# Expert numbers by two register loads, one-hot operands in groups of eight, and the second attention fed one pair further ahead

## The chip, the cores and the metric

The kernel runs on one core of one Trainium2 chip. The metric is device time in microseconds, from the chip's own timing of a whole launch. The span is the time from the first to the last instruction of a profiled execution. TensorE does the products, VectorE and ScalarE the elementwise work, GpSimd elementwise work and indirect DMAs, SyncE issues the plain DMAs. The engines run side by side; each works through its own queue in order, and they wait for one another through counting semaphores.

## What is computed

Two layers over 2048 tokens (32 sequences of 64) of 128 features:

```python
x = x + block_sparse_attention(layernorm(x), ctx)        # 16 heads
x = x + moe(layernorm(x))                                # 8 experts, 2 per token, a shared expert
x = x + attention(layernorm(x), ctx)                     # one head of 128
x = x + piecewise_linear_gelu_ffn(layernorm(x))          # 128 -> 512 -> 128

def moe(x):                                              # x: 2048 x 128
    scores = softmax(x @ gate_w.T)                       # 8 experts
    ids = top_k(scores, 2)                               # 2 experts for each token
    h = silu(x @ g[e].T) * (x @ u[e].T)                  # 176 wide, for the chosen experts
    out = sum over chosen e of scores[e] * (h @ down[e].T)
    shared = silu(x @ sg.T) * (x @ su.T) @ sd.T          # 352 wide
    return out + sigmoid(x @ shared_gate.T) * shared
```

## The kernel before

Tokens lie in 16 tiles of 128 (NT), taken in 8 pairs (g) or 4 quarters of four tiles (q). A product in full precision is three products of high and low parts; a low part is what is left when the high part is subtracted (low_part, line 1156, or hid_low on GpSimd, line 1743). The order of work on each engine is written out by hand, engine by engine; nothing is planned by a program. Five stages matter here.

**End of the first attention, logits** (lines 623 to 639 on TensorE). x_turn(q) turns a quarter of the normalised x, ScalarE and VectorE make its high and low parts (x_high, x_low), and logits(q) forms gate logits. x_turn(3) stands behind logits(2).

**Routing** (lines 640 to 665 on TensorE, 1468 to 1487 on VectorE). VectorE picks two experts per token, counts tokens per expert, and gives each of the 4096 picks a slot in 39 blocks (NBLK) of 128 rows, each block of one expert (route_diff to slots). To turn this into a list of token numbers per block, the table is a product: for each of the 32 groups j of picks (NPICK) VectorE writes a one-hot of the row times the token number (one_hots, one instruction per j, line 1368; eight buffers, RSLOT), and TensorE adds onehot[j] x inblk[j] into one bank (table, line 575). ids_out copies the result, and GpSimd gathers blocks by it (gather_block). VectorE's block_experts counts the expert number of each block into eb. Between these, the first half of the shared expert is done in chunks n: gate(n) and up(n) on TensorE, silus(n) and hid_high(n) on ScalarE, products(n) on VectorE, hid_low(n) on GpSimd, shared_down(n) on TensorE; keep_y(0) on ScalarE follows hid_high(3), ahead of silus(5), and waits for shared_down(2). On GpSimd hid_low(4) stands ahead of the waits for xn_out and ids_ready and of the gathers (lines 1765 to 1772).

**Expert blocks** (lines 666 to 676). In step s TensorE turns block s (block_turn), then forms gate and up of block s-1 (block_up), turns the hidden rows of s-2 (hidden_turn) and forms the down product of s-3 (block_down). block_up first loads the block's expert number from eb into a register (line 592), with a check of its bounds; the weights' columns are addressed by it. ScalarE, VectorE and SyncE finish the blocks; four gather buffers.

**Rest of the shared expert** (680 to 690; VectorE 1495 to 1502): chunks 6 to 11, on VectorE products(n), then hid_low(n-1).

**Second attention** (693 to 769 on TensorE). GpSimd gathers each pair's expert rows (gather_rows, four indirect DMAs), VectorE adds them to x and takes statistics (combine, which ends in veps), GpSimd turns veps into rstd (rstds, norm 2), VectorE normalises (normal1), TensorE turns (q1_turn), ScalarE and VectorE split (q1_high, q1_low), TensorE projects (q1_proj), and scores1, diffs1, exps1, sums1, p1_turn, values1 and add_v follow; add_v ends in the statistics of the last norm, for which GpSimd makes rstds of norm 3. In step g (attend1 on VectorE, line 1537) the order is normal1(g+2), diffs1(g+1), sums1(g), q1_low(g+2), combine(g+3), add_v(g-1). GpSimd's order is gather_rows(g), rstds(g-1, 2), rstds(g-5, 3) (lines 1775 to 1781). keep_warm are products whose result nobody reads: four twice a step from step 2 on.

The feed-forward part follows (lines 773 to 837, ff_turn first).

Of the kernel before, what the change touches and what calls it, by code (L numbers as in the profile page):

```python
# [19 lines left out]
F32 = mybir.dt.float32  # L20
# [7 lines left out]
P = 128  # L28
# [24 lines left out]
RSLOT = 8  # L53
# [72 lines left out]
def values_bank(t):  # L126
# [11 lines left out]
    cnt_set nblk_set below_set fb_set slots_set picked_set slot_set blk_set row_set inblk_set ebx_set ebn_set  # L138
# [19 lines left out]
def two_layers(nc, x_d, ctx_d, w_d, wff_d, bias_d, moe_d, down_d, route_d, const_d, out_d):  # L158
    xn_d = nc.dram_tensor("xn_rows", (NT * P, P), F32).ap()
    y_d = nc.dram_tensor("y_rows", (NBLK * P, P), F32).ap()  # L160
    with ExitStack() as ctx:
# [13 lines left out]
        down_x = sb("down_x", [P, NEXP * HX])  # L175
# [65 lines left out]
        cnt_i = sb("cnt_i", [P, 2, NEXP], I32)  # L241
# [10 lines left out]
        eb = sb("eb", [1, NBLK], I32)  # L252
# [53 lines left out]
        for name in """  # L306
            ctx_in0 ctx_in1 w_in w_rest_in const_in x_in x_rest_in raw_in0 raw_in1 down_in route_in out_done
# [6 lines left out]
            onehot_set table_done ids_ready eb_ready xn_out  # L314
# [8 lines left out]
            fxn_ready fxT_done fxT_hi fxT_lo up_done n_ready base_ready frac_ready glo_done ghi_done diff3_ready  # L323
# [19 lines left out]
        def _(sp):  # L343
# [15 lines left out]
            sp.dma_start(route[:], route_d).then_inc(S["route_in"], 16)  # L359
            sp.dma_start(down_x[:], down_d).then_inc(S["down_in"], 16)  # L360
# [22 lines left out]
        def _(pe):  # L383
# [202 lines left out]
            expert = {}  # L586

            def block_up(b):
                if b == 0:
                    pe.wait_ge(S["eb_ready"], 1)  # L590
                    pe.wait_ge(S["silu_done"], NCH_A)
                expert[b] = pe.value_load(eb[0:1, b:b + 1], min_val=0, max_val=NEXP - 1)
# [3 lines left out]
                o, cols = ps[:, b % 2, 0:GU], bass.ds(expert[b] * GU, GU)  # L596
# [14 lines left out]
            def block_down(b):  # L611
# [5 lines left out]
                for i in range(2):  # L617
                    mm = pe.matmul(ps[:, YB_BANK[b % 2], 0:P], hT_b[:, b % 2, i * P:(i + 1) * P],  # L618
                                   down_x[:, bass.ds(expert[b] * HX + i * P, P)], start=(i == 0), stop=(i == 1))
# [21 lines left out]
            pe.wait_ge(S["route_in"], 16)  # L641
            pe.wait_ge(S["down_in"], 16)
# [21 lines left out]
            shared_down(4)  # L664
            y_back(0)
# [175 lines left out]
        def _(act):  # L841
# [191 lines left out]
            def attend1(g, s, _):  # L1033
                if inside(g + 2, NPAIR):
                    q1_high(g + 2, s)
# [4 lines left out]
                if inside(g + 2, NPAIR):  # L1040
                    q1_keep(g + 2, s)
# [7 lines left out]
            q1_keep(1, 1)  # L1049
            for g in range(NPAIR - 2):  # L1050
                attend1(g, g % 2, g // 2)
# [18 lines left out]
            def ff_gelu(k):  # L1070
# [5 lines left out]
                act.activation(low[:, s, 0:m], base_i[:, s, 0:m], ACT.Gelu, scale=1 / QUANT).then_inc(S["glo_done"], 1)  # L1076
# [40 lines left out]
        def _(dve):  # L1117
# [7 lines left out]
            dve.memset(ones_f[:], 1.0)  # L1125
            dve.memset(cum[:], 0.0).then_inc(S["cum_zero"], 1)
# [156 lines left out]
            def route_first():  # L1283
                dve.wait_ge(S["route_in"], 16)
# [43 lines left out]
            def block_starts():  # L1328
                dve.wait_ge(S["pos_done"], 1)
                dve.tensor_scalar(cnt_i[:, 0], ps[:, 5, P:P + NEXP], float(P - 1), None, ALU.add).then_inc(S["route_step"], 1)  # L1330
                dve.wait_ge(S["route_step"], AT["cnt_set"])
                dve.tensor_scalar(cnt_i[:, 1], cnt_i[:, 0], 7, None, ALU.arith_shift_right).then_inc(S["route_step"], 1)
                dve.wait_ge(S["route_step"], AT["nblk_set"])
                dve.tensor_tensor(below[:], cnt_i[:, 1].unsqueeze(1).broadcast_to([P, NEXP, NEXP]), tri,
# [8 lines left out]
            def slots():  # L1343
# [14 lines left out]
                                  ALU.is_equal).then_inc(S["route_step"], 1)  # L1358

            def one_hots(lo, hi):  # L1360
                for j in range(lo, hi):
                    if j == 0:
                        dve.wait_ge(S["route_step"], AT["row_set"])
                        dve.wait_ge(S["route_step"], AT["inblk_set"])
                    if j >= RSLOT:
                        dve.wait_ge(S["table_done"], j - RSLOT + 1)
                    t = j % NT
                    dve.tensor_scalar(onehot[:, j % RSLOT], iota, row_in[:, j:j + 1], route[:, R_ID + t:R_ID + t + 1],
                                      ALU.is_equal, ALU.mult).then_inc(S["onehot_set"], 1)
# [5 lines left out]
            def block_experts():  # L1375
# [6 lines left out]
                dve.tensor_scalar(eb[:], eb_n[:], -1.0, None, ALU.add).then_inc(S["eb_ready"], 1)  # L1382
# [475 lines left out]
```

## Time and profile before

| | us |
|---|---|
| runs shown | 364.46, 370.15, 370.01 (median 370.01) |
| profiled execution | 365.84 |
| its span | 363.8 |
| mean granted clock of TensorE over the span | 0.864 |
| busy over the span: TensorE, its weight loads, VectorE, ScalarE, GpSimd | 277.4, 233.5, 265.5, 173.4, 173.8 |
| gather of a block, from issue to landing (median of 39) | 2.6 |

The profile is of one execution. Its span and about 2 us around it make the profiled execution's time. The granted clock is a share of TensorE's full 2.4 GHz: 1.0 is that level, 0.5 is 1.2 GHz. A busy share is an average over stages with different limits, so the stages are read by themselves. "Issue" as the reason of an idle time means that the engine waited for nothing that the profile shows, mostly its own queue's instructions (loads of registers, semaphores).

### The profile page before, as it was taken

To read this page: it belongs to the slowest core of one execution; us is meant where nothing else is said; L and a number is where in the kernel's file an instruction comes from. 1 tells how busy PE (TensorE), PEld (TensorE's weight loads), DVE (VectorE), ACT (ScalarE), POOL (GpSimd) and SP (SyncE) were. 2 spreads that over 40 slices of the span, in tenths; PEclk is the share of its full clock that TensorE was granted. 3 is DMA by queue.
4 is the path that set the end of the run, shared out by engine and by line. 5 is a ranking of instruction groups with operands and counts; after the bars stand their busy time and mean duration, and the time that the engine had idled before them with its cause. 6 is when DMAs were issued, how large, how long until landed. Compare 5 with 4: busy or idle time off the path is not lost. (4 is left out here: it accounts for less than half of the span.)

```text
span 363.8 us, 8456 instructions
## 1 busy us (share of the span) xinstructions
PE 277.4 (76%) x2794; PEld 233.5 (64%) x2794; DVE 265.5 (73%) x712; ACT 173.4 (48%) x383; POOL 173.8 (48%) x230
## 2 busy tenths in 40 slices
PE   6798588788887879789888999762557786487954
PEld 4798466555667748667777777442437776487854
DVE  5899769999996499725545554557678767799992
ACT  3667466665660323135545453430423225558761
POOL 3446637889872022376555540627758445340000
PEclk9889969999998568969999999996555558999998
DMA  7116100111102000013232341101111100000001
GB/s 249 44 36 225 70 2 12 52 36 49 30 2 57 4 1 0 9 43 89 72 86 78 75 78 46 37 22 37 43 36 31 30 0 2 0 4 14 31 30 43
DMA packets 14146, 16.41 MB, mean 45 GB/s; under 512 B 2288, under 2 KB 11504, under 8 KB 13984
## 3 DMA queue, kind: packets, MB, share of 16 engines
q1 hardware_dynamic: 11840, 11.33, 10.0%
q0 software_dynamic: 2272, 4.66, 5.5%
q8 instruction: 17, 0.28, 0.3%
q14 instruction: 17, 0.14, 0.1%
HBM read 11.33 MB, written 4.65 MB: 44 GB/s over the span
## 5 line engine op out<-in xcount | busy, mean ns | idle before, releaser
L1753 POOL DMA_INDIRECT arena_f<-xn_rows,ids x39 | 37.0, 950 | 25.9 <-PE ps L584 15.9
L1761 POOL DMA_INDIRECT arena_f<-y_rows,slot_u x32 | 31.0, 970 | 22.4 <-DMA y_rows<-arena_f 13.7
L1663 POOL TENSOR_TENSOR rstd<-veps,minus_half 128x2 f32<-128x2 f32 x32 | 22.9, 715 | 26.4 <-DVE veps L1145 23.4
L1416 DVE TENSOR_TENSOR arena_f<-arena_f,ps 128x176 f32<-128x176 f32 x39 | 13.2, 338 | 28.2 <-ACT arena_f L970 28.2
L1157 DVE TENSOR_TENSOR xT_lo<-ps,xT_hi 128x128 fp32r<-128x128 f32 (+1 forms) x63 | 21.5, 341 | 16.0 <-ACT xT_hi L1059 4.9
L970 ACT ACTIVATE arena_f<-ps 128x176 f32<-128x176 f32 x39 | 12.4, 317 | 26.8 <-PE ps L599 26.8
L618 PE MATMUL ps<-down_x,arena_f 128*128 x156 | 24.1, 277 | 0.1
L894 ACT COPY arena_f<-ps 128x512 f32<-128x512 f32 x32 | 17.4, 589 | 11.1 <-PE ps L454 11.1
L899 ACT ACTIVATE arena_f<-arena_f 128x1024 f32<-128x1024 f32 x16 | 16.9, 1057 | 11.9 <-DVE arena_f L1220 11.9
L597 PE MATMUL ps<-mw_hi,xT_hi 128*128 x39 | 17.0, 437 | 6.7 <-DVE arena_f L1416 4.3
L1210 DVE TENSOR_REDUCE rowmax<-ps 128x8 f32<-128x512 f32 x32 | 20.5, 681 | 1.4 <-PE ps L441 1.4
L1747 POOL TENSOR_TENSOR arena_r<-arena_f,arena_r 128x512 fp32r<-128x512 f32 x6 | 7.7, 1286 | 28.8 <-ACT arena_r L952 28.8
L1220 DVE TENSOR_TENSOR arena_f<-ps,rowmax 128x512 f32<-128x512 f32 x32 | 20.5, 681 | 1.0 <-PE ps L454 0.9
L618 PEld LDWEIGHTS ps<-down_x,arena_f 128*128 128x128 f32 x156 | 20.8, 194 | 0.3 <-issue 0.3
L454 PE MATMUL ps<-const,arena_f 128*128 128x128 f32 x128 | 19.1, 297 | 2.2 <-DVE arena_f L1220 1.7
L454 PEld LDWEIGHTS ps<-const,arena_f 128*128 128x128 f32 x128 | 15.2, 151 | 8.2 <-issue 6.0
L698 PE MATMUL ps<-const,xn 128*128 128x128 f32 x16 | 5.5, 446 | 18.7 <-DVE xn L1152 18.7
L335 PE MATMUL ps<-xT_hi,w_hi 128*128 128x256 f32 x48 | 16.2, 337 | 3.8 <-DVE xT_lo L1157 2.1
L1718 POOL TENSOR_TENSOR arena_f<-arena_f,const 128x128 f32<-128x128 f32 x32 | 14.0, 460 | 10.2 <-PE ps L471 10.0
L806 PE MATMUL ps<-wff,arena_f 128*128 128x128 f32 x128 | 18.3, 296 | 0.0
L1014 ACT CAST xT_hi<-ps 128x256 fp32r<-128x256 f32 x8 | 3.0, 373 | 31.5 <-PE ps L698 31.5
L1152 DVE TENSOR_SCALAR xn<-x,mv,rstd 128x128 f32<-128x128 f32 x32 | 16.0, 571 | 2.6 <-POOL rstd L1663 2.5
(203 smaller groups left out, 955.4 us busy)
## 6 DMA issues: line engine op xcount, KB each, us to landing
y_rows<-arena_f SPq DMA_DIRECT2D x39, 64.0 KB, 1.6
arena_f<-in_moe SPq DMA_DIRECT2D x4, 496.0 KB, 3.9
arena_f<-in_ctx SPq DMA_DIRECT2D x8, 128.0 KB, 2.4
down_x<-in_down SPq DMA_DIRECT2D x1, 1024.0 KB, 7.5
xn_rows<-xn_all SPq DMA_DIRECT2D x4, 256.0 KB, 2.3
out<-x SPq DMA_DIRECT2D x8, 128.0 KB, 1.9
x<-in_x SPq DMA_DIRECT2D x1, 768.0 KB, 6.9
arena_f<-xn_rows,ids POOLq DMA_INDIRECT x39, 2.6
```

The source lines that it names most:

```text
L454: mm = pe.transpose(ps[:, 4 + half, c * P:(c + 1) * P], prob[:, s, cc * P:(cc + 1) * P], ident)
L597: pe.matmul(o, xb_hi[:, b % 4], mw_hi[:, cols], start=True, stop=False)
L618: mm = pe.matmul(ps[:, YB_BANK[b % 2], 0:P], hT_b[:, b % 2, i * P:(i + 1) * P], down_x[:, bass.ds(expert[b] * HX + i * P, P)], start=(i == ...
L806: mm = pe.matmul(o, yq[:, k % 2, c * n + i * P:c * n + (i + 1) * P], wff[:, F_DOWN + c * P:F_DOWN + (c + 1) * P], start=False, stop=(c == ...
L894: act.copy(probT[:, s, 4 * half:4 * half + 4].rearrange("p c n -> p (c n)"), ps[:, 4 + half, :]).then_inc(S["probT_kept"], 1)
L899: act.activation(prob[:, s], prob[:, s], ACT.Exp, scale=SCALE0).then_inc(S["exp_done"], 1)
L1157: return dve.tensor_tensor(out, src, high.bitcast(F32), ALU.subtract).then_inc(S[done], 1)
L1210: dve.tensor_reduce(rowmax[:, s, 2 * half:2 * half + 2], sc, AX_X, ALU.max).then_inc(S["rowmax_ready"], 1)
L1220: dve.tensor_tensor(d, sc, m, ALU.subtract).then_inc(S["diff_ready"], 1)
L1663: pool.tensor_tensor(rstd[:, cols], veps[:, cols], minus_half[:], ALU.pow).then_inc(S[f"rstd{norm}"], 1)
L1753: pool.indirect_dma_start(xg[:, b % 4], None, xn_d, bass.IndirectOffsetOnAxis(ap=ids[:, b:b + 1], axis=0)).then_inc(S[f"xg_in{b % 4}"], 16)
L1761: pool.indirect_dma_start(y_g[:, j], None, y_d, bass.IndirectOffsetOnAxis(ap=slot_u[:, j:j + 1], axis=0)).then_inc(S[f"yg_in{g % 2}"], 16)
```

## The change

- Logits: out_proj(NT-1) and x_turn(2) go ahead of logits(0), x_turn(3) ahead of logits(2).
- Routing: one VectorE instruction makes eight one-hots (without the token number); the token number goes into inblk instead, by GpSimd (place_ids, four instructions behind hid_low(1)); table waits once per eight. One instruction of block_starts goes. On TensorE the tables go ahead of shared_down(2).
- Experts: eb holds the expert's column offset (352 times its number). block_experts on TensorE loads 40 values into registers by two loads of 20 ahead of the block loop, without the bounds check; block_up uses them. down_x is padded so that the same offset serves it (1408 KB in place of 1024).
- Rest of the shared expert: hid_low(n-1) before products(n).
- Second attention: normal1, q1_turn, q1_high, q1_low, q1_proj and q1_keep of pair g+3 instead of g+2 in step g, with a changed order on each engine; keep_warm six, twice in every step, and three times in the prologue; the wait for the last shared addition comes earlier. GpSimd's order there is untouched.
- Two input semaphores become one, one unused one goes, eb is cleared at the start.

```diff
             def table(lo, hi):
                 for j in range(lo, hi):
-                    pe.wait_ge(S["onehot_set"], j + 1)
+                    if j % RGRP == 0:
+                        pe.wait_ge(S["onehot_set"], j // RGRP + 1)
+                        pe.wait_ge(S["ids_placed"], j // RGRP + 1)
...
+            def block_experts():
+
+                pe.wait_ge(S["eb_ready"], 1)
+                half = (NBLK + 1) // 2
+                for lo in (0, half):
+                    _, cols = nc.values_load_multi_w_load_instructions(
+                        eb[0:1, lo:lo + half], engines=(mybir.EngineType.PE,), min_val=0, max_val=(NEXP - 1) * GU,
...
             def block_up(b):
                 if b == 0:
-                    pe.wait_ge(S["eb_ready"], 1)
                     pe.wait_ge(S["silu_done"], NCH_A)
-                expert[b] = pe.value_load(eb[0:1, b:b + 1], min_val=0, max_val=NEXP - 1)
...
-                o, cols = ps[:, b % 2, 0:GU], bass.ds(expert[b] * GU, GU)
+                o, cols = ps[:, b % 2, 0:GU], bass.ds(expert[b], GU)
...
             out_proj(NT - 2, 0)
-            logits(0)
             out_proj(NT - 1, 1)
             x_turn(2)
+            logits(0)
             logits(1)
+            x_turn(3)
             logits(2)
-            x_turn(3)
             logits(3)
...
             shared_down(1)
+            table(0, 8)
             up(3)
-            table(0, 8)
+            table(8, 16)
             gate(4)
-            table(8, 16)
+            table(16, 24)
+            up(4)
+            table(24, 32)
+            gate(5)
             shared_down(2)
-            up(4)
-            table(16, 24)
-            gate(5)
+            up(5)
             shared_down(3)
-            table(24, 32)
-            up(5)
+            y_back(0)
             shared_down(4)
-            y_back(0)
+            block_experts()
...
             def attend1(g, s, _):
                 if inside(g + 1, NPAIR):
                     scores1(g + 1, 1 - s)
-                if inside(g + 2, NPAIR):
-                    q1_turn(g + 2, s)
                 if inside(g, NPAIR):
                     p1_turn(g, s)
 
-                if after(g, 2):
-                    keep_warm(4, 1)
-                if inside(g + 2, NPAIR):
-                    q1_proj(g + 2, s)
+                keep_warm(6, 1)
                 if inside(g, NPAIR):
                     values1(g, s)
-                if after(g, 2):
-                    keep_warm(4, 1)
+                if inside(g + 3, NPAIR):
+                    q1_turn(g + 3, 1 - s)
+                keep_warm(6, 1)
+                if inside(g + 3, NPAIR):
+                    q1_proj(g + 3, 1 - s)
...
+            pe.wait_ge(S["sh_added"], NQ)
             q1_turn(1, 1)
+            keep_warm(6, 1)
             scores1(0, 0)
             q1_proj(1, 1)
-            pe.wait_ge(S["sh_added"], NQ)
+            keep_warm(6, 1)
+            q1_turn(2, 0)
+            keep_warm(6, 1)
+            q1_proj(2, 0)
...
+            def one_hots(i):
...
+                dve.tensor_tensor(onehot[:, s:s + RGRP], iota.unsqueeze(1).broadcast_to([P, RGRP, P]),
+                                  row_in[:, i * RGRP:(i + 1) * RGRP].unsqueeze(2).broadcast_to([P, RGRP, P]),
+                                  ALU.is_equal).then_inc(S["onehot_set"], 1)
...
             for n in range(NCH_A, NCH + 1):
+                if n > NCH_A:
+                    hid_low(n - 1)
                 if n < NCH:
                     products(n)
-                if n > NCH_A:
-                    hid_low(n - 1)
...
             def attend1(g, s, _):
-                if inside(g + 2, NPAIR):
-                    normal1(g + 2, s)
+                if inside(g + 3, NPAIR):
+                    combine(g + 3)
                 if inside(g + 1, NPAIR):
                     diffs1(g + 1, 1 - s)
                 if inside(g, NPAIR):
                     sums1(g, s)
-                if inside(g + 2, NPAIR):
-                    q1_low(g + 2, s)
                 if inside(g + 3, NPAIR):
-                    combine(g + 3)
+                    normal1(g + 3, 1 - s)
                 if inside(g - 1, NPAIR):
                     add_v(g - 1, 1 - s)
+                if inside(g + 3, NPAIR):
+                    q1_low(g + 3, 1 - s)
...
             combine(0)
             add_shared(2)
+            normal1(0, 0)
             combine(1)
-            normal1(0, 0)
             q1_low(0, 0)
+            normal1(1, 1)
             add_shared(3)
+            diffs1(0, 0)
+            q1_low(1, 1)
             combine(2)
-            normal1(1, 1)
-            q1_low(1, 1)
-            diffs1(0, 0)
+            normal1(2, 0)
+            q1_low(2, 0)
...
+            def place_ids(i):
...
+                pool.tensor_tensor(inblk[:, js], inblk[:, js],
+                                   route[:, R_ID + t:R_ID + t + RGRP].unsqueeze(2).broadcast_to([P, RGRP, NBLK]),
+                                   ALU.mult).then_inc(S["ids_placed"], 1)
+
+            hid_low(0)
+            hid_low(1)
+            for i in range(NPICK // RGRP):
+                place_ids(i)
+            hid_low(2)
+            hid_low(3)
+            hid_low(4)
             hold(pool, "xn_out", 16 * NQ)
```

## Rows read from the trace of the kernel before

**Rows 1.** Stages: length; PE, PEld, DVE, ACT, POOL busy (count); PEclk, DMA share, GB/s.

```profile
123.60:151.00 27.40, 24.45 (x118) 20.15 (x118) 24.07 (x71) 8.57 (x15) 6.40 (x5) 0.78 0.00 1
151.00:225.50 74.50, 64.71 (x408) 54.11 (x407) 37.77 (x125) 34.67 (x119) 38.31 (x40) 0.95 0.28 68
...
243.10:297.10 54.00, 32.43 (x170) 27.34 (x170) 40.16 (x166) 14.56 (x38) 34.17 (x40) 0.55 0.12 30
```

**Rows 2.** Waits, 160 to 219 us: waiter <- waited for: total us, times, longest.

```profile
PEld ps L597 <- issue: 13.0, 32, 0.5
```

**Rows 3.** TensorE's sequencer at lines 592, 598, 160 to 226 us: ns min/median/max, first, last.

```profile
L592 PEldq TENSOR_LOAD <-eb x36: 297/360/437, 162.0 to 221.0; - x36
L592 PEldq FUSED_REGOPS  x36: 151/151/151, 162.4 to 221.4; - x36
...
L598 PEldq ALU_OP  x37: 32/32/32, 160.4 to 221.9; - x37
```

**Rows 4.** Timeline of an early expert step: start, us, what, [idle before <-releaser].

```profile
163.14 0.27 PE L584 MATMUL ps<-const,arena_f 128*128 128x128 f32 x1
...
164.40 0.27 PE L584 MATMUL ps<-const,arena_f 128*128 128x128 f32 x1
...
165.46 0.94 POOL L1753 DMA_INDIRECT arena_f<-xn_rows,ids  x1 [0.32 <-issue]
```

**Rows 5.** Timeline, first product of logits(3).

```profile
120.94 0.35 PE L522 MATMUL ps<-w_hi,arena_r 128*128 128x10 f32 x1 [1.49 <-DVE arena_r L1157]
```

**Rows 6.** Timeline, end of routing and first gather.

```profile
144.60 0.59 ACT L958 COPY arena_f<-ps 128x512 f32<-128x512 f32 x1 [1.38 <-PE ps L553]
...
148.34 0.60 ACT L946 ACTIVATE arena_f<-ps 128x512 f32<-128x512 f32 x1 [3.16 <-PE ps L530]
...
148.84 0.61 ACT L952 CAST arena_r<-arena_f 128x512 fp32r<-128x512 f32 x1
148.85 1.87 PE L575 MATMUL ps<-arena_f 128*128 128x39 f32 x16
149.72 1.27 POOL L1747 TENSOR_TENSOR arena_r<-arena_f,arena_r 128x512 fp32r<-128x512 f32 x1 [4.91 <-ACT arena_r L952]
...
150.76 0.20 DVE L1373 CAST ids<-ps 128x39 uint32<-128x39 f32 x1 [1.64 <-PE ps L575]
...
151.87 1.19 POOL L1753 DMA_INDIRECT arena_f<-xn_rows,ids  x1 [0.88 <-DVE ids L1373]
```

**Rows 7.** Timeline, two products of the shared tail on VectorE.

```profile
231.73 0.69 DVE L1389 TENSOR_TENSOR arena_f<-arena_f,ps 128x512 f32<-128x512 f32 x1 [0.95 <-issue]
...
234.89 0.69 DVE L1389 TENSOR_TENSOR arena_f<-arena_f,ps 128x512 f32<-128x512 f32 x1 [1.87 <-issue]
```

**Rows 8.** Timeline, prologue of the second attention.

```profile
243.16 1.26 DVE L1432 SCALAR_TENSOR_TENSOR x<-arena_f,gl,x 128x128 f32<-128x128 f32 x4
...
251.72 0.73 POOL L1663 TENSOR_TENSOR rstd<-veps,minus_half 128x2 f32<-128x2 f32 x1
```

**Rows 9.** Timeline, step 3 of the second attention.

```profile
274.78 1.25 DVE L1432 SCALAR_TENSOR_TENSOR x<-arena_f,gl,x 128x128 f32<-128x128 f32 x4
...
277.28 0.60 DVE L1530 SCALAR_TENSOR_TENSOR x<-ps,stat,x 128x128 f32<-128x128 f32 x2
...
279.06 0.17 DVE L1145 TENSOR_SCALAR veps<-mv 128x2 f32<-128x2 f32 x1
...
279.41 0.69 POOL L1663 TENSOR_TENSOR rstd<-veps,minus_half 128x2 f32<-128x2 f32 x1 [0.21 <-DVE veps L1145]
...
280.27 1.02 POOL L1761 DMA_INDIRECT arena_f<-y_rows,slot_u  x1 [0.17 <-issue]
...
281.53 1.30 DVE L1432 SCALAR_TENSOR_TENSOR x<-arena_f,gl,x 128x128 f32<-128x128 f32 x4
...
285.05 0.74 POOL L1663 TENSOR_TENSOR rstd<-veps,minus_half 128x2 f32<-128x2 f32 x1
```

**Rows 10.** Waits of VectorE, 225 to 311 us.

```profile
DVE xT_lo L1157 <- ACT xT_hi L1059: 1.8, 1, 1.8
```

More of the change, by code:

```diff
@@ L52 @@
 NPICK = NT * TOPK
-RSLOT = 8
+RGRP = 8
+RSLOT = 2 * RGRP
 FF = 512
@@ L174, in two_layers @@
         mw_lo = sb("mw_lo", [P, MW], F32R)
-        down_x = sb("down_x", [P, NEXP * HX])
+        down_x = sb("down_x", [P, NEXP * GU])
         route = sb("route", [P, R_COLS])
@@ L358, in _ @@
                 sp.dma_start(raw[:, j], moe_d[:, j * RAW:(j + 1) * RAW]).then_inc(S[f"raw_in{j}"], 16)
-            sp.dma_start(route[:], route_d).then_inc(S["route_in"], 16)
-            sp.dma_start(down_x[:], down_d).then_inc(S["down_in"], 16)
+            sp.dma_start(route[:], route_d).then_inc(S["expert_in"], 16)
+            sp.dma_start(down_x[:], down_d).then_inc(S["expert_in"], 16)
             sp.dma_start(wff[:], wff_d).then_inc(S["wff_in"], 16)
@@ L584, in block_turn @@
                 pe.transpose(ps[:, XB_BANK[b % 2], 0:P], xg[:, b % 4], ident).then_inc(S["xb_turned"], 1)
-            expert = {}
+            expert = []
+            def block_experts():
[4 more added lines that the diff above has]
+                        eb[0:1, lo:lo + half], engines=(mybir.EngineType.PE,), min_val=0, max_val=(NEXP - 1) * GU,
+                        skip_runtime_bounds_check_because="a count of experts made on the chip, times a constant")
+                    expert.extend(cols)
             def block_up(b):
                 if b == 0:
-                    pe.wait_ge(S["eb_ready"], 1)
                     pe.wait_ge(S["silu_done"], NCH_A)
-                expert[b] = pe.value_load(eb[0:1, b:b + 1], min_val=0, max_val=NEXP - 1)
                 pe.wait_ge(S["xb_lo_set"], b + 1)
@@ L618, in block_down @@
                     mm = pe.matmul(ps[:, YB_BANK[b % 2], 0:P], hT_b[:, b % 2, i * P:(i + 1) * P],
-                                   down_x[:, bass.ds(expert[b] * HX + i * P, P)], start=(i == 0), stop=(i == 1))
+                                   down_x[:, bass.ds(expert[b] + i * P, P)], start=(i == 0), stop=(i == 1))
                 mm.then_inc(S["bd_done"], 1)
@@ L1049, in _ @@
             q1_keep(1, 1)
+            q1_high(2, 0)
+            q1_keep(2, 0)
             for g in range(NPAIR - 2):
@@ L1125, in _ @@
             dve.memset(ones_f[:], 1.0)
+            dve.memset(eb[:].bitcast(F32), 0.0)
             dve.memset(cum[:], 0.0).then_inc(S["cum_zero"], 1)
@@ L1283, in route_first @@
             def route_first():
[L1284 removed]
+                dve.wait_ge(S["expert_in"], 32)
                 dve.wait_ge(S["gexp_done"], 1)
@@ L1357, in slots @@
                                   blk_i[:].unsqueeze(2).broadcast_to([P, NPICK, NBLK]),
[L1358 to L1369, printed above, removed]
+                                  ALU.is_equal).then_inc(S["inblk_set"], 1)
+            def one_hots(i):
+                if i == 0:
+                    dve.wait_ge(S["route_step"], AT["row_set"])
+                if i >= 2:
+                    dve.wait_ge(S["table_done"], (i - 1) * RGRP)
+                s = i % 2 * RGRP
+                dve.tensor_tensor(onehot[:, s:s + RGRP], iota.unsqueeze(1).broadcast_to([P, RGRP, P]),
+                                  row_in[:, i * RGRP:(i + 1) * RGRP].unsqueeze(2).broadcast_to([P, RGRP, P]),
+                                  ALU.is_equal).then_inc(S["onehot_set"], 1)
             def ids_out():
@@ L1763, in gather_rows @@
                                                     S[f"yg_in{g % 2}"], 16)
-            for n in range(NCH_A - 1):
-                hid_low(n)
+            def place_ids(i):
+                if i == 0:
+                    hold(pool, "inblk_set", 1)
+                    pool.wait_ge(S["expert_in"], 32)
+                t = i * RGRP % NT
+                js = slice(i * RGRP, (i + 1) * RGRP)
+                pool.tensor_tensor(inblk[:, js], inblk[:, js],
[8 more added lines that the diff above has]
+            hid_low(4)
             hold(pool, "xn_out", 16 * NQ)
@@ L1834 @@
     x_down[:, 0:INTER] = a["L0_ffn_experts_down"].transpose(0, 2, 1)
-    x_down = chunks(x_down.reshape(NEXP * HX, P))
+    x_down = chunks(x_down.reshape(NEXP * HX, P)).reshape(P, NEXP, HX)
+    x_down = np.concatenate([x_down, np.zeros((P, NEXP, GU - HX), np.float32)], axis=2).reshape(P, NEXP * GU)
     p = np.arange(P)
```

42 lines of the change are left out of this document (20 added, 22 removed).

## Prediction, made before the result was known

> **What bounds the kernel now.** I read first the table of stages [rows 1]. It shows which stages the edits fall in, and that they have different limits. In the routing stage (123.6 to 151.0 us) TensorE is busy 24.45 of 27.40 us, at a mean granted clock of 0.78. In the expert blocks (151.0 to 225.5) TensorE is busy 64.71 of 74.50 us at 0.95. In the second attention (243.1 to 297.1) VectorE is busiest with 40.16 of 54.00 us, GpSimd has 34.17, TensorE 32.43 at a clock of 0.55.
>
> Second, the waits of the expert loop. The largest idle time of TensorE's weight loads is "issue": 13.0 us in 32 steps ahead of line 597 [rows 2]. No other engine is waited for there. The sequencer rows of line 592 say what fills it: a register load of 360 ns (median), then 151 ns of register work, in every block [rows 3]. They stand in TensorE's queue between the turn of one block and the first product of the next. Where that work fell in other waiting, a step took 1.26 us, 163.14 to 164.40 [rows 4]. GpSimd needs 0.94 + 0.32 = 1.26 us for one gather, so it could just keep up.
>
> Third, the timelines around the other edits, used below.
>
> **The change part by part**, in the times of the profiled execution (365.84 us, span 363.8).
>
> *Logits reordered.* Ahead of the last logits TensorE stood 1.49 us for VectorE [rows 5], because the last turn of x waited behind a whole group of logits. Now that group fills the gap. I take 1.3 of the 1.49 us; the bounds are 0 and 1.49. Routing starts that much earlier: -1.3.
>
> *One-hots in eight, ids moved to GpSimd, tables ahead of the shared chunks.* This shortens VectorE's chain to the ids. But the first gather has two gates. Before, the ids were set at 150.96 and GpSimd's last hid_low ended at 150.99; the gather began at 151.87 [rows 6]. GpSimd's order keeps hid_low(4) ahead of the gathers. It needs ScalarE's hid_high(4), which stands behind silu(5), which stands behind keep_y(0), and that needs shared_down(2). The new order puts shared_down(2) behind all four tables and gate(5); before, it stood ahead of two of the tables. TensorE is the busy engine there, so silu(5), which began at 148.34, moves by: -1.3 (logits), +1.9 (one more table of 1.87 ahead of it), +0.75 (keep_y of 0.59 with its handover now directly ahead of it). The gather starts 1.35, say 1.4 us **later**, though the ids come some 2.7 us earlier. What would be late next without this gate are the ids, so the bounds are -2.7 and +2.5. The four place_ids on GpSimd cost nothing: by size, 312 of 512 elements at 1.27 us is about 0.8 each, and the hid_low behind them has slack until products(2) is turned into its high part. If that cover went, they would cost up to 3.2 us. The moved memset, the joined semaphores and the dropped one lie in stretches that have slack; the enlarged load of down_x is issued some 90 us before its first use. Nothing for these.
>
> *Loads out of the expert loop.* The 13.0 us go [rows 2], and so does the first block's load, about 0.8 us. Against that stands GpSimd's floor of 1.26 a step against 1.3 expected for TensorE: close, so I take 13.5 of 13.8. The bounds are -10 (GpSimd's floor with a hiccup every few gathers) and -14. The register work inside the products (addresses) stays.
>
> *The two new loads.* They stand in TensorE's queue behind shared_down(4), ahead of the first block turn. Every block waits behind them. How much is hidden: shared_down(4) needs hid_low(4), which ends 0.9 us before the first gather issues; the gathered rows land about 2.7 us later; less the product itself (0.7) and handovers, about 2.5 us are free. No row has a load of many registers. The lower bound is two loads at the price of one register each, 0.72 us: fully hidden. The upper bound is 40 registers at 0.36 = 14.4 us, of which 11.9 show. A further register inside one load should lie between the 32 ns of a plain register operation and the 360 ns of a whole load [rows 3]. I take the geometric middle, 0.11, since neither row is nearer: 2 x (0.36 + 19 x 0.11) = 4.9 us, so **+2.3**.
>
> The Trainium skill, "Runtime: NRT & Kernel Launch", section "Instruction fetch mechanics", says that such a load costs about 200 ns per register even in bulk. By the Trainium skill's figure the sum below would be 3 us higher; no row here shows a bulk load.
>
> *Shared tail (225.5 to 243.1).* VectorE did products(n) and then hid_low(n-1), and TensorE's shared_down and up stood in between: one round took 3.16 us [rows 7]. With hid_low first, a round is hid_low 0.69, products 0.69, ScalarE's high part 0.61 and handovers, 2.25 us. Four rounds gain 0.9 each, and the first hid_low, now ahead of a product that was ready, loses 1.3 to 1.4: **-2.2**. The bounds are 0 and -4.
>
> *Second attention, one pair ahead.* The amount of VectorE's work is the same; its order isn't, and GpSimd's order is **not changed**. In it rstds(g-1) of the second normalisation stands behind the gathers of pair g, and the third normalisation's rstd of an early pair stands ahead of the next gathers. Before, normal1 stood at the start of the next step, behind add_v, and this never showed. Now normal1(g+3) stands in the same step as combine(g+3), three small groups behind it.
>
> Prologue: combine(0) at 243.16, rstd of pair 1 only at 251.72 to 252.45, because pair 2's gathers stand ahead of it [rows 8]. VectorE filled this with add_shared(3) and combine(2); now normal1(1) is in front of both and waits about 2 us, and diffs1(0) behind it waits for a scores1 that stands behind fillers (2.7 us). Worked through to combine(5), which began 31.6 us after combine(0), I get 33.4: **+1.8**.
>
> Steps 2 and 3: add_v sets veps of the third norm (279.06 + 0.17); the rstd follows at 279.41, then four gathers from 280.27, then the rstd of the second norm, 285.05 to 285.79 [rows 9]. That is 6.6 us from veps to rstd. VectorE has between them only q1_low (0.4), combine (274.78 to 277.28, 2.5 with its statistics) and the diffs and sums (1.2), 4.1 in all. It waits 2.5 us, in each of the two steps that still have gathers: **+5.1**. The diffs and sums that stood ahead of combine(7) now stand behind it: +1.1. In return the 1.8 us that VectorE stood for the first feed-forward turn [rows 10] nearly go, as TensorE is done earlier there: -1.6. Attention together **+6.4**; bounds: -5 (no wait of GpSimd, and the prologue clean) and +9.
>
> *Fillers.* A step of VectorE takes 6.75 us, combine to combine, 274.78 to 281.53 [rows 9]; TensorE's work in it, with them and at the lower clock, is about 5.7; they don't bind. If they lift the granted clock from 0.55, the waits behind them in the prologue shrink by about 1.5 us; I take none.
>
> **Sum:** +1.4 - 13.5 + 2.3 - 2.2 + 6.4 = -5.6 us. 365.84 - 5.6 = **360.2**. The profiled execution lies between the runs shown (364.46, 370.15, 370.01), 4.2 under their median; the sum holds for its level.
>
> **Rivals.**
> *Cheap register loads.* If a further register costs under 50 ns the two loads are hidden, and if the fillers also lift the clock 1.5 more goes: 357.9 to 356.4. For it: the plain register operation of 32 ns. Against: a single load takes ten times that.
> *Attention gains.* GpSimd's rstd comes in time (gathers faster, or the clock shortens the prologue so that GpSimd is ahead), and the two waits vanish: 355, with cheap loads 352. For it: VectorE stands 13.8 of 54.00 us there [rows 1], handovers included, and the lead could remove some. Against: the order of GpSimd, read from the code.
> *Dear registers, slower than before.* Each of the 40 registers pays a whole load: TensorE stands 14.4 us ahead of the first block turn, 11.9 of them open, and the clock, at its lower level after the standstill, costs about 2 in the first blocks: 365.84 - 7.9 + 13.9 = 371.8. It decides from 10.4 us for the two loads, 0.26 per register. For it: 0.30 is the least any load took. Against: the wait for the engine's queue is in that figure once per load.
> *Registers read one by one.* If each is a read of its own at two thirds of the least single load, 0.20 us, the two loads take 8 us, 5.5 open: 363.4. For it: a single load varies from 0.30 to 0.44 as one read would. Against: nothing in the trace, it is only farther from the plain operation. The rule of the Trainium skill's page "Runtime: NRT & Kernel Launch" is this case.
> *The change doesn't do what it says*: block loop at GpSimd's floor with waits for free buffers, so that only 10 of 13.8 go: 363.7.
>
> **How the numbers follow.** Forecast (358.5 to 363) 0.38; cheap loads 0.24; attention gains 0.18; 363 to 366.5, by registers read one by one or GpSimd's floor, 0.11; slower than before 0.09, of which over 2%, where dear registers and a longer prologue meet, 0.05. About 2%, 7.3 us here, is what can be told from no change. Faster by over 2% (under 358.5) are cheap loads and attention gains: 0.42. Within 2%: 0.38 + 0.11 + 0.04 = 0.53. Slower 0.05. The range 352 to 368 leaves out the end of the attention case and the dear registers; its upper end covers the level of the upper runs.
>
> **What would show it.** Line 597's "issue" idle near zero and block turns 1.3 us apart: the loop. The length of the two register loads and the idle time ahead of the first block turn: their price. ids set well before the first gather, which follows GpSimd's hid_low: the gate. VectorE's wait for GpSimd's rstd at line 1152's normal1 of pairs 5 and 6, about 2.5 us each: attention. Products 2.25 us apart in the shared tail. I am wrong if the loads take under 2.5 us or over 10, or if VectorE doesn't wait for rstd.

## The result, and the profile after

The changed kernel takes 354.74 us (median of 4 runs, 352.53 to 355.52). The kernel before took 368.23 in the runs taken with it (364.46 to 370.15). The ratio is 0.9697, 95% interval 0.961 to 0.9783: faster by 3.0%. Some runs, two of these four among them, lie over 1.5% above the quickest of their kernel; ratios, and the medians from here on, leave them out (365.46 for the kernel before), and of the one experiment profiled in such a run (the loads alone in the old kernel) only the stretches from the first gather on are read. The profiled executions are 355.52 (span 353.6) and 365.84 (span 363.8); the accounts below use these two, 10.3 us apart.

The two spans, cut at the same events (us):

| stretch | before | after | difference |
|---|---|---|---|
| start to the first routing instruction on VectorE | 124.91 | 124.04 | -0.87 |
| to the first gather | 26.96 | 27.65 | +0.69 |
| to the first turn of hidden rows | 8.68 | 8.68 | 0 |
| to the end of the last block | 64.90 | 52.35 | -12.55 |
| to combine(0), the shared tail | 17.71 | 14.93 | -2.78 |
| to the first high part of the feed-forward | 55.28 | 61.40 | +6.12 |
| to the end | 65.41 | 64.52 | -0.89 |

Stages of the kernel after, with columns as in [rows 1]:

```profile
113.00:117.00 4.00, 4.00 (x20) 4.00 (x20) 1.49 (x5) 0.00 (x0) 0.88 (x2) 0.50 0.24 66
...
124.00:151.70 27.70, 22.60 (x121) 18.04 (x119) 20.58 (x46) 8.70 (x15) 11.06 (x10) 0.90 0.00 1
151.70:212.70 61.00, 57.06 (x401) 53.18 (x402) 35.13 (x117) 34.10 (x118) 38.32 (x40) 0.92 0.37 83
212.70:227.70 15.00, 13.10 (x57) 9.45 (x55) 8.86 (x18) 7.35 (x13) 8.17 (x8) 1.00 0.16 44
227.70:289.10 61.40, 40.72 (x235) 34.73 (x237) 39.72 (x163) 15.14 (x39) 34.26 (x40) 0.64 0.10 26
```

The first of these stretches in the kernel before:

```profile
113.00:117.00 4.00, 3.34 (x26) 3.28 (x26) 2.54 (x9) 0.59 (x1) 1.55 (x3) 0.76 0.00 0
```

The expert blocks now hold TensorE 57.06 of 61.00 us, against 64.71 of 74.50 [rows 1]; the granted clock there is no higher (0.92, before 0.95), so it isn't the clock that made them shorter. In the second attention VectorE's work is the same (39.72 us, before 40.16), but it is spread over 61.4 us.

**The two bulk loads**, on TensorE's sequencer (ns min/median/max, first and last start), and the timeline around them:

```profile
L596 PEldq TENSOR_LOAD <-eb x2: 1368/1458/1548, 151.7 to 153.3; - x2
```

```profile
150.22 0.62 ACT L967 CAST arena_r<-arena_f 128x512 fp32r<-128x512 f32 x1 [0.25 <-DVE arena_f L1405]
150.25 1.26 POOL L1765 TENSOR_TENSOR arena_r<-arena_f,arena_r 128x512 fp32r<-128x512 f32 x1 [5.22 <-PE ps L554]
...
151.69 1.19 POOL L1771 DMA_INDIRECT arena_f<-xn_rows,ids  x1 [0.18 <-issue]
...
154.71 0.45 PE L587 MATMUL ps<-const,arena_f 128*128 128x128 f32 x1 [2.12 <-DMA arena_f<-xn_rows,ids]
...
164.55 0.27 PE L587 MATMUL ps<-const,arena_f 128*128 128x128 f32 x1
...
165.81 0.27 PE L587 MATMUL ps<-const,arena_f 128*128 128x128 f32 x1
```

Forty registers cost 1.55 + 1.37 = 2.92 us, 0.07 each. The loads start with the first gather (151.68) and end at 154.66; the first block turn starts at 154.71, right behind them. Its line names the gather, but in this trace the gathered rows had landed at 154.42, so the loads ended last, by 0.24 us. The turn comes 3.02 us after the gather's start, 2.75 before; at the first turn of hidden rows nothing of this is left (8.68 us after the gather in both). Block turns are 1.26 us apart. What ended the idle time of the loop's engines, 160 to 210 us:

```profile
POOL arena_f L1771 <- issue: 11.2, 33, 0.7
...
POOL arena_f L1771 <- PE ps L587: 1.4, 1, 1.4
PEld ps L587 <- DMA arena_f<-xn_rows,ids: 1.1, 2, 0.5
```

The 13.0 us of "issue" on TensorE [rows 2] are gone. GpSimd now goes from gather to gather with 0.3 us of issue between; TensorE even waits for gathered rows in two steps.

**The first gather's gate.**

```profile
146.92 0.20 DVE L1389 CAST ids<-ps 128x39 uint32<-128x39 f32 x1 [0.97 <-PE ps L578]
148.38 0.58 ACT L973 COPY arena_f<-ps 128x512 f32<-128x512 f32 x1 [4.91 <-PE ps L554]
148.86 0.61 ACT L961 ACTIVATE arena_f<-ps 128x512 f32<-128x512 f32 x1
149.35 0.62 ACT L967 CAST arena_r<-arena_f 128x512 fp32r<-128x512 f32 x1
```

The ids are there at 147.12, 3.8 us earlier than before [rows 6]. The gather starts at 151.69, right behind hid_low(4) (150.25 to 151.51). Backwards from it: hid_high(4) at 149.35, silu(5) at 148.86, keep_y(0) at 148.38, which waited 4.91 us for shared_down(2). The line of hid_low(4) names PE's L554, a shared_down; by the code it waits only for shared_down(1), long done, so it was hid_high(4), which ended at 149.97.

**The second attention**, step 2, VectorE and GpSimd:

```profile
259.95 0.17 DVE L1162 TENSOR_SCALAR veps<-mv 128x2 f32<-128x2 f32 x1
260.30 0.69 POOL L1681 TENSOR_TENSOR rstd<-veps,minus_half 128x2 f32<-128x2 f32 x1 [2.79 <-DVE veps L1162]
261.16 1.14 POOL L1779 DMA_INDIRECT arena_f<-y_rows,slot_u  x1 [0.17 <-issue]
...
262.83 0.17 DVE L1162 TENSOR_SCALAR veps<-mv 128x2 f32<-128x2 f32 x1
...
266.05 0.74 POOL L1681 TENSOR_TENSOR rstd<-veps,minus_half 128x2 f32<-128x2 f32 x1
266.93 0.60 DVE L1169 TENSOR_SCALAR xn<-x,mv,rstd 128x128 f32<-128x128 f32 x2 [2.88 <-POOL rstd L1681]
```

The second norm's veps is set at 262.83 + 0.17, while GpSimd, after the third norm's rstd, is in four gathers until 266.04. VectorE stands 2.88 us, and 2.88 again one step later (276.21).

**The shared tail**, VectorE:

```profile
220.57 0.69 DVE L1174 TENSOR_TENSOR arena_r<-arena_f,arena_r 128x512 fp32r<-128x512 f32 x1 [0.94 <-ACT arena_r L967]
221.18 0.68 DVE L1405 TENSOR_TENSOR arena_f<-arena_f,ps 128x512 f32<-128x512 f32 x1
222.69 0.69 DVE L1174 TENSOR_TENSOR arena_r<-arena_f,arena_r 128x512 fp32r<-128x512 f32 x1 [0.82 <-ACT arena_r L967]
223.29 0.68 DVE L1405 TENSOR_TENSOR arena_f<-arena_f,ps 128x512 f32<-128x512 f32 x1
```

A round takes 2.11 us here, against 3.16 [rows 7].

### The profile page after: what moved, and what is told of

Read it like the earlier page. It is cut to its first block, busy times and chain, and to the rows that moved or that the text cites. A ratio compares the mean times of both kernels' runs of the same rounds, so it can differ in the third digit from the quotient of the medians.

```text
span 353.6 us, 8437 instructions
## 1 busy us (share of the span) xinstructions
PE 279.3 (79%) x2852; PEld 241.1 (68%) x2852; DVE 260.1 (74%) x684; ACT 174.4 (49%) x383; POOL 178.5 (50%) x234
## 4 chain that ended last, share of the span: by engine, by line
DVE 40%; PE 24%; issue 20%; POOL 11%; DMA 2%; ACT 2%; DVEq 0%; SPq 0%; POOLq 0%; ACTq 0%
DVE arena_f L1237 5%; POOL arena_f L1771 5%; DVE xn L1169 4%; DVE rowmax L1227 4%; POOL arena_f L1779 3%; DVE arena_f L1613 3%; DVE arena_f L1632 2%; PE ps L455 2%; DVE moments L1153 2%; POOL rstd L1681 2%; PE ps L751 2%; DVE arena_f L1603 2%; PE ps L442 2%; DVE v L1198 2%; PE ps L480 1%
## 5 line engine op out<-in xcount | busy, mean ns | idle before, releaser
L751 PE MATMUL ps<-w_hi 128*128 128x256 f32 x126 | 27.4, 366 | 0.0
L751 PEld LDWEIGHTS ps<-w_hi 128*128 128x128 f32 x126 | 23.2, 262 | 0.0
L1432 DVE TENSOR_TENSOR arena_f<-arena_f,ps 128x176 f32<-128x176 f32 x39 | 13.2, 338 | 13.6 <-ACT arena_f L985 10.4
L336 PE MATMUL ps<-xT_hi,w_hi 128*128 128x256 f32 x48 | 17.0, 353 | 7.4 <-issue 3.9
L455 PE MATMUL ps<-const,arena_f 128*128 128x128 f32 x128 | 18.9, 295 | 2.0 <-DVE arena_f L1237 1.3
L1722 POOL TENSOR_TENSOR arena_f<-arena_f,const 128x512 f32<-128x512 f32 x16 | 16.6, 1042 | 2.4 <-PE ps L442 2.2
```

Source lines behind the costliest of these rows:

```text
L455: mm = pe.transpose(ps[:, 4 + half, c * P:(c + 1) * P], prob[:, s, cc * P:(cc + 1) * P], ident)
L751: pe.matmul(ps[:, bank, 0:PW], w_hi[:, 0:P], w_hi[:, 0:PW], start=True, stop=True)
```

## Experiments

The theory: the loop's register loads are the gain (12 to 13 us); the bulk loads cost nothing because the first gather is awaited anyway; the tail gives 2 to 3; the new attention order gives 6 back, because GpSimd's order was not changed with it. The rivals: the reordered routing or the clock carries the gain; the longer attention is only an effect of the earlier start. Medians below are to be held against 354.74.

**Loads back in the loop** (undoes one part).

```diff
-            block_experts()
+            pe.wait_ge(S["eb_ready"], 1)
...
+                expert.append(pe.value_load(eb[0:1, b:b + 1], min_val=0, max_val=(NEXP - 1) * GU))
                 pe.wait_ge(S["xb_lo_set"], b + 1)
```

> The changed kernel, with the expert number read again by one register load in each of the 39 block steps, and no bulk loads ahead of the loop. Theory (the loads in the loop were the cost): a step takes 1.65 to 1.7 us again instead of 1.26, the loop's end comes 12 to 14 us later, the kernel takes 366 to 369. Rival (the reordered tables, tail and GpSimd's earlier start gave a good part of the gain): the kernel loses less than 8 us. The bulk loads' own cost is the part by which the first block turn moves: up to 0.5 us earlier if they are hidden, 2.3 if they stand open as predicted.

Measured: 367.58 us (10 runs, 366.24 to 368.60), 1.0076 of the kernel before (1.0036 to 1.0116): 12.8 slower than the changed kernel. The waits, 160 to 219 us:

```profile
PEld ps L609 <- issue: 12.7, 33, 0.5
```

From the first gather to the first hidden turn it takes 8.68 us, as with the bulk loads and before; from there to the end of the last block 64.23, against 52.35 with the bulk loads and 64.90 before. The loop is the whole gain; the other parts together leave the kernel 0.8% slower than before.

**The bulk loads alone, in the kernel before** (with the address scaled and down_x widened as they need).

```diff
+            def block_experts():
+                pe.wait_ge(S["eb_ready"], 1)
+                half = (NBLK + 1) // 2
+                for lo in (0, half):
+                    _, cols = nc.values_load_multi_w_load_instructions(
...
-                expert[b] = pe.value_load(eb[0:1, b:b + 1], min_val=0, max_val=NEXP - 1)
```

> The kernel before, with one part of the change alone: the expert numbers are read into registers by the two bulk loads ahead of the block loop. Theory (the loop is worth 12 to 13 us, the two loads cost nothing because the first gather is awaited anyway): block steps of 1.26 us, the first block turn within 0.5 us of where it was, 353 to 355, about what the whole change gives. Rival (the rest of the change was needed for it, because the ids came at the same moment as GpSimd's last hid_low, or the loads stand open as predicted): 356 to 359.

Measured: 353.19 us (three runs, 352.53 to 357.38), ratio 0.9686 (0.9603 to 0.9768), as much as the whole change (0.9697). From the first hidden turn to the last block's end it takes 52.9 us (before 64.9).

**One load per register, ahead of the loop** (the disputed price).

```diff
-                for lo in (0, half):
+                for lo in range(NBLK):
...
-                        eb[0:1, lo:lo + half], engines=(mybir.EngineType.PE,), min_val=0, max_val=(NEXP - 1) * GU,
+                        eb[0:1, lo:lo + 1], engines=(mybir.EngineType.PE,), min_val=0, max_val=(NEXP - 1) * GU,
```

> The changed kernel with the 39 expert numbers read by one load each, still ahead of the loop. Theory (a load has a fixed price of about 0.3 us and a further register inside one costs about 0.06): 39 loads take 13 to 15 us, the first block turn comes 10 to 11.5 us later than 154.71, 363 to 366. Rival (back to back, single loads overlap, so a register costs 0.07 us either way): the first block turn moves by under 1 us, 354 to 356.

Measured: 365.18 us (median of 9, 364.14 to 365.53), 10.4 slower. The loads, and what TensorE's weight loads waited for (140 to 175 us):

```profile
L595 PEldq TENSOR_LOAD <-eb x39: 295/302/498, 151.8 to 165.8; - x39
```

```profile
PEld ps L587 <- issue: 13.9, 1, 13.9
```

Back to back a single load costs 0.302 us and one comes every 0.367 (14.3 us for 39). In a bulk load the 19 further registers cost (1.368 - 0.302) / 19 = 0.056 us each. Of the 14.3 us, 10.4 stand open (19.09 us from first gather to first hidden turn, not 8.68).

**The old order in the tail.**

```diff
-                if n > NCH_A:
-                    hid_low(n - 1)
                 if n < NCH:
                     products(n)
+                if n > NCH_A:
+                    hid_low(n - 1)
```

> The changed kernel with the shared tail's order as before (products ahead of hid_low). Theory: the period of the products goes from 2.2 back to 3.16 us, combine(0) comes 2.2 to 2.8 us later after the last block, 357 to 357.5. Rival (the tail is shorter because it runs at another clock, or add_shared was the gate): under 1 us.

Measured: 357.67 us, 2.9 slower. From the last block's end to combine(0) it takes 17.80 us, not 14.93. The theory holds.

**The old attention order** on TensorE, ScalarE and VectorE (GpSimd is the same in both). VectorE's part:

```diff
-                if inside(g + 3, NPAIR):
-                    combine(g + 3)
+                if inside(g + 2, NPAIR):
+                    normal1(g + 2, s)
...
-                    normal1(g + 3, 1 - s)
+                    combine(g + 3)
```

> The changed kernel with the second attention's order on TensorE, ScalarE and VectorE as it was before (two pairs ahead, its fewer fillers). Theory (the new order costs what the prediction said): from combine(0) to the first feed-forward low part it takes 55.5 to 57 us instead of 62.0, and the kernel is 5 to 7 us faster than the changed one, 348 to 350. Rival (the longer stretch is an effect of the earlier combine(0), with GpSimd's queue the same in both): 0 to 2 us faster.

Measured: 347.41 us (346.66 to 347.87), 7.3 faster than the changed kernel, ratio 0.9496 (0.9391 to 0.9601). From combine(0) to the first feed-forward high part 54.47 us, not 61.40. VectorE's wait for rstd in that stretch:

```profile
DVE xn L1165 <- POOL rstd L1675: 1.0, 1, 1.0
```

**GpSimd's third-norm rstds last** (new attention kept).

```diff
-                if g >= 5:
-                    rstds(g - 5, 3)
+            for g in range(4):
+                rstds(g, 3)
```

> The changed kernel, with GpSimd's third-norm rstds of pairs 0 to 3 moved behind all gathers and all second-norm rstds. Theory (the two waits of 2.88 us at VectorE's normal1 of pairs 5 and 6 are what the third-norm rstd ahead of the gathers costs): both fall below 0.5 us and the kernel is 4 to 6 us faster than the changed one, about 350. Rival (VectorE would only stand elsewhere, for scores or exponentials behind TensorE's fillers): waits of the same size appear at the diffs or at combine's inputs, and the kernel gains less than 1.5 us.

Measured: 350.14 us (348.03 to 350.90), 4.6 faster. The stretch falls from 61.40 to 55.67 us, 5.73, about the two waits of 2.88, which are gone. Waits for rstd there, before the edit and with it:

```profile
DVE xn L1169 <- POOL rstd L1681: 9.1, 5, 2.9
```

```profile
DVE xn L1169 <- POOL rstd L1681: 3.5, 3, 2.2
```

What is left lies in the first steps, 2.2 us of it for pair 1.

**No fillers in the second attention.**

```diff
                 if inside(g, NPAIR):
                     p1_turn(g, s)
-                keep_warm(6, 1)
```

> The changed kernel without the filler matmuls of the second attention (prologue and loop; those of its last two pairs stay). Theory (VectorE and GpSimd set the pace there, fillers are worth nothing): the time stays within 1.5 us of the changed kernel, though the granted clock in the attention falls to 0.5. Rival A (fillers keep the clock up and TensorE's answers come sooner): 2 to 5 us slower, and VectorE's waits for scores and turns grow. Rival B (fillers stand in front of needed products): 1.5 to 3 us faster, the waits of 2.70 us at the first diffs and of 2.19 us in the prologue shrink.

Measured: 353.40 us (352.78 to 354.40), 1.3 faster by the medians, with ranges that overlap, and within what the theory gave. The stage:

```profile
227.30:288.30 61.00, 31.04 (x143) 20.69 (x145) 39.74 (x165) 15.11 (x39) 34.29 (x40) 0.53 0.10 27
```

The fillers raise the granted clock there from 0.53 to 0.64, but the stage takes 61.0 us without and 61.4 with them. Without them the wait at the first diffs is 1.8 us, not 2.70, as rival B said; the waits for rstd stay (9.0 us, before 9.1), and so does the stage.

**keep_y(0) one place later on ScalarE.**

```diff
-                if n == SC + 1:
+                if n == SC + 2:
                     keep_y(0)
```

> The changed kernel with ScalarE's keep_y(0) moved behind its hid_high(4). Theory (the first gather waits for GpSimd's hid_low(4), this for hid_high(4), and this for keep_y(0) and shared_down(2)): hid_low(4) and the first gather come 0.8 to 1.3 us earlier, the first block turn too if the loads stay hidden, 353.5 to 354.3. Rival (TensorE's second product of the last chunk or shared_down(4) is next in line at the same moment): the gather moves, the first block turn does not, time unchanged within 0.4 us.

Measured: 354.04 us (6 runs, 352.28 to 354.31), 0.7 faster by the medians.

```profile
150.57 1.19 POOL L1771 DMA_INDIRECT arena_f<-xn_rows,ids  x1 [0.18 <-issue]
```

```profile
153.59 0.30 PE L587 MATMUL ps<-const,arena_f 128*128 128x128 f32 x1 [2.06 <-DMA arena_f<-xn_rows,ids]
```

Gather and first turn both come 1.12 us earlier, so the chain from keep_y(0) to the gather is as told. Whether the time follows isn't shown: 0.7 us is within the spread of the runs.

**Towards a better version.** First, the old attention with both small edits above:

> The changed kernel with keep_y(0) behind hid_high(4), the second attention's order as before, and GpSimd's third-norm rstds of pairs 0 to 3 behind the second-norm ones. Theory (the parts add up: -7.3 for the attention, -0.7 to -1.1 for the gather gate, -1 for VectorE's last wait of 1.0 us for rstd): 345 to 346.5. Rival (the old order hides that wait already and the earlier gather is swallowed): 347 to 347.5.

Measured: 346.21 us (three runs, 345.74 to 347.88; ratio 0.9489, 0.9433 to 0.9546), not to be told from the old attention alone. The wait of 1.0 us stayed: it is pair 2's, whose rstd stands behind the gathers of pair 3 and behind no third-norm rstd.

Then, from that kernel, combine(0) split into its sums and its statistics, inside the tail:

```diff
                 if n < NCH:
                     products(n)
+                if n == NCH - 2:
+                    combine_rows(0)
+                if n == NCH - 1:
+                    combine_stats(0)
```

> The same kernel, and VectorE does combine(0) in two parts inside the shared tail, where it idles 0.7 to 0.9 us a round, not behind it. Theory (VectorE's work bounds the second attention, so work moved into idle time shortens the whole): 2.3 us of work leave, 0.7 come back as a longer tail, 1.2 to 2 us faster than without. Rival (the tail's round is VectorE's hand-over chain, and the attention's start waits for the last shared chunk): 0 to 0.5 us faster, or slower.

Measured: **343.43 us** (342.38 to 344.29), ratio 0.9389 (0.9344 to 0.9434). From the last block's end to the first feed-forward high part it takes 66.6 us, not 69.1: 2.5 fewer. VectorE's work in it is the same (48.84 us, without the edit 49.15); what fell is its idle time, from 20.0 to 17.7 us, as part of combine(0) now fills gaps of the tail.

And the new attention order with GpSimd leading too (a third semaphore for the rows gathered ahead):

```diff
+            for g in range(3):
+                gather_rows(g)
+            rstds(0, 2)
+            for g in range(3, NPAIR):
+                gather_rows(g, 0)
+                rstds(g - 2, 2)
+                gather_rows(g, 1)
...
-            keep_warm(6, 1)
             scores1(0, 0)
```

> The changed kernel with keep_y(0) behind hid_high(4), the new attention order kept, and GpSimd's order changed with it: gathers of three pairs first, then each second-norm rstd between the two halves of the next gathers, third-norm rstds of pairs 0 to 3 last; scores of pair 0 ahead of the fillers, combine(2) ahead of the first diffs. Theory (the lead is worth nothing only because GpSimd's queue did not lead): VectorE's waits for rstd fall below 0.5 us, the stretch from combine(0) to the first feed-forward high part from 61.4 to 51 to 54 us, 343 to 347. Rival (the old order is as good, since VectorE's work bounds both): 54 to 56 us, 346 to 348.

Measured: 344.48 us (343.28 to 345.82), ratio 0.9431 (0.9389 to 0.9474).

```profile
225.80:276.90 51.10, 34.60 (x227) 29.48 (x229) 39.55 (x163) 15.11 (x38) 32.54 (x39) 0.77 0.12 30
```

```profile
DVE xn L1169 <- POOL rstd L1681: 1.8, 3, 0.8
```

The stretch takes 51.1 us, not 61.4, and 54.2 in the old order with the same small edits. Some 1.8 us of waits for rstd remain, more than the 0.5 expected. So the lead with GpSimd in step is worth about 3 us in this stretch, and 1.7 by the medians, where the ranges just touch. Which of this run's edits gives it (the gathers of three pairs first, the rstds between halves of the gathers, the scores ahead of the fillers), or whether the granted clock has a part (0.77, with the old order 0.62), wasn't separated.

Both together:

> The version with the lead on all engines (keep_y(0) later, GpSimd's queue led too) and combine(0) done inside the shared tail. Theory (the two gains lie in different stretches, tail and attention, and VectorE's work is what both shorten): 1.2 to 2.5 us faster than the lead alone, 342 to 343.3, the best of all. Rival (with the lead the attention's start is set by TensorE or by the second gathers, so that the earlier combine(0) only adds idle time at the next wait): 344 to 345.

Measured: 344.31 us (five runs, 342.59 to 344.83), ratio 0.9373 (0.9271 to 0.9474): not to be told from either alone.

```profile
229.25 0.65 DVE L1169 TENSOR_SCALAR xn<-x,mv,rstd 128x128 f32<-128x128 f32 x2 [2.09 <-POOL rstd L1703]
```

The rival held: normal1(0) now stands 2.09 us, since GpSimd's rstd of pair 0 is queued behind the third pair's gathers. Splitting those as well was not tried. The last three versions can't be told apart; the lowest median is 343.43 us, 3.2% under the changed kernel.

## Why the prediction was right or wrong

The time lies inside the range, but 5.5 us under the forecast and on the other side of the 2% bound. The waits of the expert loop, the tail and the attention came as told. Three terms of the sum were mis-sized: the two new loads, the logits and the first gather. The last two errors (1.6 us too hopeful, 2.0 us too wary) nearly cancelled, which is luck. The time is also that of the rival "attention gains" (355), but by another way: the attention lost 6.1 us.

**Loads out of the loop (-13.5), two new loads (+2.3).** Taken together -11.2; measured -12.55. The mis-sized step is the geometric middle of 0.11 us for a further register: it costs 0.056, so the loads took 2.92 us, not 4.9, just above the 2.5 that the prediction named as a sign of being wrong. The first gather hides them but for 0.24 us, of which the first hidden turn shows nothing. That is the outcome of the rival "cheap register loads", though its condition, under 0.05, was just missed: as the loads start with the gather, 2.7 us of them were free, not 2.5. The loop gave its 13.0 of "issue" less about half a microsecond: TensorE waits for gathered rows in two steps, at the floor of GpSimd that the prediction named. The first block's load, charged with 0.8, gave nothing, as it was hidden before too (8.68 us from the first gather to the first hidden turn in both). The Trainium skill, "Runtime: NRT & Kernel Launch", section "Instruction fetch mechanics", gives about 200 ns per register for this instruction even in bulk, in a page that speaks of loads from HBM; here, from the tile eb in on-chip memory, the runs show 73 ns a register in bulk and 302 ns for a load of one. The dear-registers rival became real with a load for each register: 14.3 us, 10.4 of them open, near the 14.4 and 11.9 that it named; yet that kernel ends at 365.18, not slower than before, for the other parts gave more than the rival had.

**Logits (-1.3).** Not found in this profile: from the first turn of x to routing's start it takes 19.75 us, before 19.49. The wait of 1.49 us is gone, but TensorE was at a granted clock of 0.50 already from 113 to 117 us, where it had 0.76 before, and it worked without a pause through these products at the lower level (1.2 GHz). In the twelve profiles of the new order the stretch takes 18.2 to 19.8, median 18.9, so by the median about half of the forecast, -0.6, is there.

**The first gather (+1.4).** The gate was right: the ids came 3.8 us earlier, and the gather only 0.18. The size was not. Without the -1.3 of the logits the term says +2.65 from routing's start; there silu(5) came 1.39 later and the gather 0.69. The 0.70 between these two was overlooked: before, the gather stood 0.88 us behind the late ids [rows 6]; now it follows hid_low(4) by 0.18. The rest may be in part the clock: TensorE had 0.90 in this stage, before 0.78 [rows 1]. In profiles of the new order where the lower level lasted as long as before (6.8 us) the gather comes 0.9 to 1.2 us later from routing's start than before. What else made this delay smaller than charged stays open.

**Shared tail (-2.2).** Measured -2.78 and, undone, +2.9: the rounds are 2.1 to 2.4 us, about as worked out, and the first round lost 1.0, not the 1.3 to 1.4 charged to it.

**Second attention (+6.4).** Measured +6.12 in the profile, and 7.3 by the old order put back. The two waits of 2.5 were 2.88 each, the prologue's wait for pair 1 was 2.19 (forecast 2), the one for scores 2.70 (forecast 2.7). From combine(0) to combine(5) it took 32.7 us, 1.1 more than before (forecast 1.8 more). That one edit of GpSimd's order takes back 5.7 shows that its queue is the cause.

**Fillers (0).** Nothing here contradicts it: without any of them the kernel is 1.3 us faster by the medians, within the spread, and the stage takes the same. They did lift the clock, but the 1.5 us that the prologue's waits might have shrunk by didn't come.

**Outside the sum.** Of the 4.7 us between forecast difference and measured difference, about 2.0 lie where the sum has no term: 1.13 ahead of the logits, since the first turn of x came that much earlier, and 0.89 in the feed-forward part. Single executions of the kernel before vary from 362.1 to 370.4, so such a share of one pair of profiles is not explained. By the medians the gain is 10.7 us, about that of the profiles.

## What to carry to other kernels

Price a thing that is read once per iteration also as one bulk read ahead of the loop, and look for a wait that hides it: here that one part gave as much as the whole change. If a stage of several engines is to run one step further ahead, move it in every engine's queue: with one engine left in the old order the lead cost 6 to 7 us, with all of them moved it gained 2 to 3. Where the reordered part's busiest engine sets the pace, look for idle time of that engine in the stage ahead of it and move work there.

## What the runs showed of the hardware

A bulk load of 20 registers on TensorE's queue takes 1.37 us, where 20 loads of one take 7.3 (0.367 each, 14.3 for 39). The first load of the kernel took about 0.2 us more than the next: 498 against 302 ns for one register, 1548 against 1368 for twenty. In the second attention, where VectorE waited for GpSimd, a granted clock 0.11 higher bought no time (0.53 and 61.0 us, 0.64 and 61.4 us).
